# A graph network kernel: the batch loop written out, keys without a mask, and one PSUM copy for keys and features

## What was changed

The batch loop becomes a plain sequence of steps, and semaphore counts become constants. Some increments of the semaphore `settled`, which nothing waits for, go. The keys lose the factor that set them to zero where there is no edge: the gathered adjacency is zero there, so such a match adds zero. Row ends are kept in one table for all batches, from which their maximum is taken once at the end, in place of a running maximum. The transposed adjacency stays in a ring of six buffers, in place of two buffers and two further copies (`adjL`, `adjM`). Keys and features of a pair of tiles leave PSUM in one copy.

```diff
         def steps(eng, step):
-            for n in range(-5, 12):
-                step(Batch(0, n))
-            with eng.Fori(3, NB // 4 - 2) as k:
-                for c in range(4):
-                    step(Batch(k, c))
-            for n in range(NB - 8, NB + 8):
-                step(Batch(0, n))
+            for n in range(-5, NB + 8):
+                step(Batch(n))
...
-        Ksb = sb("Ksb", [P, 2, 2, P])
-        Gsb = [sb(f"Gsb{k}", [P, T]) for k in range(4)]
+        KG = [sb(f"KG{k}", [P, TILES, 2, P]) for k in range(4)]
...
-                wait(act, S["w_d"], TILES * b.n + 2 * (h - 1))
-                a(Ksb[:, (b.p2 + h) % 2], psT[:, k:k + 2, 0, :], ACT.Copy)
                 if t == 1:
+                    wait(act, S["w_d"], TILES * (b.n - 3))
                     wait(act, S["msg_d"], TILES * (b.n - 3))
-                a(Gsb[b.p4][:, (t - 1) * P:(t + 1) * P].rearrange("p (k n) -> p k n", k=2), psT[:, k:k + 2, 2, :],
-                  ACT.Copy).then_inc(S["gc_d"], 1)
+                a(KG[b.p4][:, t - 1:t + 1, :, :], psT[:, k:k + 2, 0:3:2, :], ACT.Copy).then_inc(S["gc_d"], 1)
...
-                            v.scalar_tensor_tensor(parts[q.pp][:, k, 0, :], rank[:, k, :],
-                                                   oo[q.pp][:, 0, k:k + 1], maskT[:, k, :],
-                                                   ALU.add, ALU.mult).then_inc(S["key_d"], 1)
-                    if t == 6:
-                        wait(dve, S["most_d"], c)
-                        v.tensor_tensor(most[:, :], most[:, :], oo[q.pp][:, 1, :], ALU.max)\
-                         .then_inc(S["most_d"], 1)
+                            v.tensor_scalar(parts[q.pp][:, k, 0, :], rank[:, k, :], oo[:, 0, c, k:k + 1], None,
+                                            ALU.add).then_inc(S["key_d"], 1)
...
-                        v.tensor_copy(adjT[q.pp][:, :, :], psA).then_inc(S["adjT_d"], 1)
+                        v.tensor_copy(adjT[c % RING][:, :, :], psA).then_inc(S["adjT_d"], 1)
...
-                    g.tensor_scalar(maskT[:, :, :], aT, 0.0, 0.0, ALU.is_equal, ALU.is_equal).then_inc(S["maskT_d"], 1)
...
-                    g.tensor_copy(adjM[r.pp][:, :, :], adjL[r.pp][:, :, :]).then_inc(S["adjM_d"], 1)
...
-                    g.tensor_copy(adjL[r.pp][:, :, :], adjT[r.pp][:, :, :]).then_inc(S["adjL_d"], 1)
```

More of the change, by code:

```diff
@@ L47 @@
 LIMIT = T
+RING = 6
 C_ID, C_U, C_US, C_TC, C_NO = 0, P, 2 * P, 3 * P, 3 * P + TILES
@@ L57, with __init__ @@
 class Batch:
-    def __init__(self, k, c):
-        self.k, self.c = (0, 4 * k + c) if isinstance(k, int) else (k, c)
-        self.static = isinstance(k, int)
+    def __init__(self, n):
+        self.n = n
     def __add__(self, d):
[L65 to L69, removed]
+        return Batch(self.n + d)
     @property
     def pair(self):
-        return self.c // 2 if self.static else 2 * self.k + self.c // 2
+        return self.n // 2
     @property
     def half(self):
-        return self.c // 4 if self.static else self.k + self.c // 4
+        return self.n // 4
     @property
     def p4(self):
-        return self.c % 4
+        return self.n % 4
     @property
     def p2(self):
-        return self.c % 2
+        return self.n % 2
     @property
     def pp(self):
-        return (self.c // 2) % 2
+        return (self.n // 2) % 2
     def within(self, nb):
-        return not self.static or 0 <= self.c < nb
+        return 0 <= self.n < nb
 def wait(eng, sem, count):
-    if not (isinstance(count, int) and count <= 0):
+    if count > 0:
         eng.wait_ge(sem, count)
@@ L161, in build @@
         parts = [sb(f"parts{k}", [P, 2, 5, P], F32R) for k in range(2)]
-        adjT = [sb(f"adjT{k}", [P, 2, P]) for k in range(2)]
+        adjT = [sb(f"adjT{k}", [P, 2, P]) for k in range(RING)]
         rfb = [sb(f"rfb{k}", [P, 2, P]) for k in range(2)]
@@ L166, in build @@
         maskN = sb("maskN", [P, 2, P], BF16)
-        maskT = sb("maskT", [P, 2, P], BF16)
         deg = sb("deg", [P, 2], BF16)
-        oo = [sb(f"oo{k}", [P, 2, 2]) for k in range(2)]
-        most = sb("most", [P, 2])
+        oo = sb("oo", [P, 2, NB // 2, 2])
         Qend = sb("Qend", [P, T], F16)
@@ L190, in build @@
         xb = sb("xb", [P, 2, P])
-        adjL = [sb(f"adjL{k}", [P, 2, P]) for k in range(2)]
-        adjM = [sb(f"adjM{k}", [P, 2, P]) for k in range(2)]
         yT = sb("yT", [P, 2, P])
@@ L235, in build @@
             bn1_d mv1_d rs1_d nm1_d h1_d h1Tp h1T_d rfp rf_d rfhi rfS_d rfb_d adjQ_d
-            adjTp adjT_d ahi adjS_d maskN_d maskT_d rank_d rank_c deg_d offs_d oo_d key_d most_d
+            adjTp adjT_d ahi adjS_d maskN_d rank_d rank_c deg_d offs_d oo_d key_d
             Qe_d Qb_d Q_d kx_d w_d et_d erow_d dsq_d gau_d x_d ex_d hid_d gw_d gc_d msg_d y_mm
-            yT_d dp ds_d abs_d dexp_d dln_d dsp_d ep xb_d adjL_d adjM_d x2_d bn2_d mv2_d rs2_d nm2_d h2_d
+            yT_d dp ds_d abs_d dexp_d dln_d dsp_d ep xb_d x2_d bn2_d mv2_d rs2_d nm2_d h2_d
             ve1_d ng1_d ve2_d ng2_d settled hn_p1 hn_c1 hn_p2 hn_c2 z_p zs_d zabs_d zexp_d zln_d zsig_d zgate_d
@@ L272, in last_pair @@
         def last_pair(o):
-            return o.static and o.c == NB - 2
+            return o.n == NB - 2
         def steps(eng, step):
-            for n in range(-5, 12):
-                step(Batch(0, n))
-            with eng.Fori(3, NB // 4 - 2) as k:
-                for c in range(4):
-                    step(Batch(k, c))
-            for n in range(NB - 8, NB + 8):
-                step(Batch(0, n))
+            for n in range(-5, NB + 8):
+                step(Batch(n))
         BANK_USES = [[("e", lambda b: b + -E_STEP, "x2_d", 1, 1), ("z2", lambda b: b + -Z2_STEP, "zs_d", 2, 2),
@@ L319, in load_x @@
                 wait(sp, S["h1_d"], 2 * q.pair - 2)
-                settle(sp, S)
                 sp.dma_start(xin[q.pp][:, :, :], x[bass.ds(q.n, 2)].rearrange("b n d -> n b d"))\
@@ L332, in step @@
             def step(b):
-                if b.static and b.c == -5:
-                    load_x(Batch(0, 0))
+                if b.n == -5:
+                    load_x(Batch(0))
                     sp.dma_start(cst[:, :], packed).then_inc(S["w_in"], 16)
@@ L337, in step @@
                     load_adj(b + 4)
-                if b.static and b.c == -4:
+                if b.n == -4:
                     sp.dma_start(iota[:, :], slots.to_broadcast((P, T))).then_inc(S["iota_in"], 16)
@@ L387, in _ @@
             pe.wait_ge(S["w_done"], 2)
-            pe.wait_ge(S["w_cast"], 7)
+            pe.wait_ge(S["w_cast"], 6)
             def first_product(e, c):
@@ L394, in first_product @@
                     rows, pairs = e.n + 2, e.pair + 2 + e.p2
-                    pe.wait_ge(S["erow_d"], min(rows, NB) if e.static else rows)
-                    pe.wait_ge(S["oo_d"], min(pairs, NB // 2) if e.static else pairs)
+                    pe.wait_ge(S["erow_d"], min(rows, NB))
+                    pe.wait_ge(S["oo_d"], min(pairs, NB // 2))
                 wait(pe, S["ex_d"], 2 * e.n + c)
@@ L443, in rows_and_offsets @@
                 m, q = b + -1, prep_pair(b)
-                wait(pe, S["oo_d"], min(q.pair, NB // 2) if b.static else q.pair)
+                wait(pe, S["oo_d"], min(q.pair, NB // 2))
                 if m.within(NB):
@@ L488, in rest_products @@
                     pe.wait_ge(S["h2_d"], 2 * d + 2)
-                    pe.wait_ge(S["adjM_d"], d + 1)
+                    pe.wait_ge(S["adjT_d"], d + 1)
                     bank_free(pe, b, "hn1")
-                    both(lambda k: mm(psA[:, k, :], hs[0][:, k, :], adjM[s.pp][:, k, :])).then_inc(S["hn_p1"], 1)
+                    both(lambda k: mm(psA[:, k, :], hs[0][:, k, :], adjT[s.pair % RING][:, k, :])).then_inc(S["hn_p1"], 1)
                 s, d = b + -Z1_STEP, (b + -Z1_STEP).pair
@@ L499, in rest_products @@
                     bank_free(pe, b, "hn2")
-                    both(lambda k: mm(psA[:, k, :], hs[1][:, k, :], adjM[s.pp][:, k, :])).then_inc(S["hn_p2"], 1)
+                    both(lambda k: mm(psA[:, k, :], hs[1][:, k, :], adjT[s.pair % RING][:, k, :])).then_inc(S["hn_p2"], 1)
                 s, d = b + -Z2_STEP, (b + -Z2_STEP).pair
@@ L512, in step @@
             def step(b):
-                if b.static and b.c == FLAGS_STEP + 1:
+                if b.n == FLAGS_STEP + 1:
                     pe.wait_ge(S["flags_d"], 1)
@@ L523, in step @@
                         read = TILES * b.n + t - 2
-                        wait(pe, S["w_d"], min(read, TILES * NB) if b.static else read)
+                        wait(pe, S["w_d"], min(read, TILES * NB))
                     if e.within(NB):
@@ L549, in _ @@
             v = nc.vector
-            v.memset(most[:, :], 0.0).then_inc(S["w_cast"], 1)
             v.memset(half_c[:, :], 0.5).then_inc(S["w_cast"], 1)
@@ L561, in _ @@
             v.tensor_copy(wT[:, 4, :], psA[:, 0, :]).then_inc(S["w_done"], 1)
-            dve.wait_ge(S["w_cast"], 7)
```

(53 more changed lines are left out.)

## The program it belongs to

```python
# x, adj: (64, 128, 128) float32
h = relu(layernorm(x))
g = exp(coeff * (adj[..., None] - offsets) ** 2)          # 64 offsets per edge
Wf = (ssp(g @ W1.T + b1) @ W2.T + b2) * adj[..., None]
y = einsum('bjf,bijf->bif', h @ Wa.T, Wf * adj[..., None])
x = x + ssp(y @ Wd1.T + bd1) @ Wd2.T + bd2
h = relu(layernorm(x))
for _ in range(2):
    h = silu((adj @ h) @ W + b)
out = x + h
```

## Baseline

| | |
|---|---|
| median of 3 runs | 847.87 us |
| span of the profiled execution | 847.2 us |
| TensorE matmul (PE) busy | 776.8 us, 92% |
| TensorE weight load (PEld) busy | 671.6 us, 79% |
| VectorE (DVE) busy | 702.2 us, 83% |
| ScalarE (ACT) busy | 691.4 us, 82% |
| GpSimd (POOL) busy | 546.8 us, 65% |
| mean granted TensorE clock | 0.979 |

### One profiled run, no edit

The page is one execution under the profiler, slowest core; times in us unless marked ns, Lnnn a source line. Parts: engine busy times, 40 slices in busy tenths (PEclk is TensorE's granted clock), DMA queues, the critical chain, the costliest instruction groups (busy, mean ns, idle before and its releaser), DMA issues. The chain is left out here.

```text
span 847.2 us, 24819 instructions
## 1 busy us (share of the span) xinstructions
PE 776.8 (92%) x5638; PEld 671.6 (79%) x5638; DVE 702.2 (83%) x2898; ACT 691.4 (82%) x1697; POOL 546.8 (65%) x803
## 2 busy tenths in 40 slices
PE   2799999999999999999999999999999999999972
PEld 1578888888888888888888888888888888888762
DVE  3768888898888889888888988888898888888652
ACT  2577889888888988889898888989888898888853
POOL 4756766766686676668767666876766687665210
PEclk9889999999999999999999999999999999999995
DMA  3111110111111011111101211110111111101100
GB/s 102 30 51 51 52 56 27 57 59 44 47 56 56 25 53 56 46 45 56 56 27 52 56 47 44 56 56 28 51 56 48 43 57 52 43 27 45 51 7 12
DMA packets 46814, 39.87 MB, mean 47 GB/s; under 512 B 4784, under 2 KB 38192, under 8 KB 46768
## 3 DMA queue, kind: packets, MB, share of 16 engines
q1 hardware_dynamic: 46768, 39.35, 15.7%
HBM read 34.81 MB, written 4.52 MB: 46 GB/s over the span
## 5 line engine op out<-in xcount | busy, mean ns | idle before, releaser
L381 PE MATMUL psT<-parts,Q 128*128 128x384 f32 (+1 forms) x1280 | 271.1, 335 | 12.3 <-DVE Wsc L584 5.7
L584 DVE SCALAR_TENSOR_TENSOR Wsc<-Ksb,cst,psT 128x128 f32<-128x128 f32 x640 | 196.1, 344 | 71.9 <-ACT Gsb L842 69.2
L960 POOL TENSOR_TENSOR Q<-Qbeg,Qend 128x640 fp32r<-128x640 f16 x128 | 182.3, 1445 | 58.1 <-DVE Qbeg L606 32.1
L381 PEld LDWEIGHTS psT<-wT,hid 128*128 128x128 f32 x1280 | 168.5, 190 | 57.0 <-issue 56.1
L381 PEld LDWEIGHTS psT<-parts,Q 128*128 128x128 f32 x1280 | 194.6, 193 | 21.6 <-issue 14.0
L381 PE MATMUL psT<-wT,hid 128*128 128x128 f32 x1280 | 208.1, 285 | 1.1 <-DVE msg L592 0.7
L381 PE MATMUL psY<-Wsc,msg 128*128 128x128 f32 x1280 | 196.7, 276 | 0.0
L592 DVE SCALAR_TENSOR_TENSOR msg<-psT,eT,Gsb 128x128 f32<-128x128 f32 x640 | 193.8, 344 | 1.6 <-PE psT L381 1.2
L381 PEld LDWEIGHTS psY<-Wsc,msg 128*128 128x128 f32 x1280 | 170.9, 192 | 1.6
L942 POOL TENSOR_SCALAR tt<-mv 128x2 f32<-128x2 f32 x64 | 25.5, 398 | 193.7 <-DVE mv L574 191.4
L839 ACT ACTIVATE Ksb<-psT 128x256 f32<-128x256 f32 x320 | 122.5, 383 | 16.5 <-PE psT L381 14.0
(11 more groups left out here) (96 smaller groups left out, 1351.9 us busy)
## 6 DMA issues: line engine op xcount, KB each, us to landing
eb<-edge_values SPq DMA_DIRECT2D x128, 160.0 KB, 3.1
xin<-in_x SPq DMA_DIRECT2D x32, 128.0 KB, 2.4
adjin<-in_adj SPq DMA_DIRECT2D x32, 128.0 KB, 2.7
xpost<-in_x SPq DMA_DIRECT2D x32, 128.0 KB, 2.7
out<-res SPq DMA_DIRECT2D x32, 128.0 KB, 2.6
edge_values<-erow SPq DMA_DIRECT2D x64, 5.0 KB
cst<-in_packed SPq DMA_DIRECT2D x1, 582.5 KB, 4.2
iota<-in_slots SPq DMA_DIRECT2D x1, 320.0 KB, 5.7
```

Of the source, the lines that this page charges most:

```text
L381: return nc.tensor.matmul(o, a, b, start=start, stop=stop)
L584: v.scalar_tensor_tensor(Wsc[b.p4][:, t * P:(t + 1) * P], Ksb[:, (b.p2 + c) % 2, t % 2, :], tcol[:, t:t + 1], psT[:, bank(b, t), 1, :], AL ...
L960: g.tensor_tensor(Q[m.p2][:, part], Qbeg[:, part], Qend[:, part], ALU.subtract)\
```

## Expected

TensorE was taken to set the pace mid-run. Its wait for rf (12 to 17 us), the loop (2 us), and smaller waits and ends (2 us) gave about 848 - 18 = 830 us, range 814 to 843 us.

## Timing with the edit

Faster: a run takes 2.3% less time than it did.

The kernel after takes 827.85 us (median of 4 runs, 826.86 to 829.80) against 847.88 us before. The ratio is 0.9769, with a 95% interval from 0.9755 to 0.9783: 2.3% faster, some 20 us. The profiled execution after took 829.80 us, with a span of 827.4 us.

The account below looks back on a forecast made before the run.

Parts of the forecast that it names:

- three terms of its sum: Gains on TensorE: 12 to 17 us from its wait for rf, 2 us from the loop, 2 us from smaller waits and ends.
- the loop: Batch loop written out: next to nothing gained, 0 to 4 us, entered in the sum as 2 us.
- TensorE's wait for `rf`: TensorE waiting for ScalarE's copy of rf, 23.2 us in 27 waits: about half to three quarters goes, 12 to 17 us.
- the rest: TensorE's smaller waits and the ends of the run: 2 us gained together.
- The step that failed: TensorE mid-run: busy 60.45 of 63 us written out, 61.05 in the loop, so one speed and 0 to 4 us gained.
- The step through ScalarE's copy of `rf`: Odd step: four pairs finished before the copy bring it 0.4 to 0.5 us earlier, cutting TensorE's wait by 12 to 17 us.
- The direction of the copy: Merged PSUM copy on ScalarE: about 655 ns, 120 ns less than two, 38 us over 320 pairs; VectorE waits less.
- The light parts: Simpler VectorE key operation, no running maximum, less GpSimd work: little reaches TensorE directly; smaller waits and ends put at 2 us.
- The way to the other side: TensorE full and hiding the relief, longer code stalling 44 former loop batches some 0.2 us each: about 856 us; slower given 0.06.

## Afterwards

### Why the time was right and its reasons were not

The predicted 830 us lies 2 us from the measured 827.85 us and the range held it. None of the three terms of its sum held: the loop was worth 9.6 us and not 2 us, TensorE's wait for `rf` gave 2.3 us and not 12 to 17 us, and the rest, put at 2 us, was worth some 10 us (4.6 us for the merged copy by another way, 5.7 us for the lighter work). Their errors cancelled, so that the total came out is luck.

**The main cause is the batch loop, which the prediction priced at 0 to 4 us.** With the loop written out alone the kernel took 837.64 us against 847.26 us, ratio 0.9885 (0.9867 to 0.9902): 9.6 us of the 20 us. Next to the merged copy it is worth some 7 us (841.01 us with the merged copy alone, 833.76 us with both), still the largest single part. The step that failed was to compare TensorE's busy time and its number of matmuls in two stretches of 63 us, 455 in written-out code and 454 in the loop, and to conclude that both run at one speed. The loop costs 2%, or 9 matmuls of such a stretch, and other stretches of the same loop held 446 to 459, because a stretch of five batches cuts the pairs of batches at different places. The distance between the same matmul of batches four apart shows the cost at once: 49.38 us in the loop, 48.39 us written out, 48.06 us in the kernel after. At a turn of the loop TensorE starts its next expansion (the product with Q that brings keys, adjacency and features into PSUM) 0.75 us after a scatter in place of 0.38 us, and its taken branch is 0.2 us long; in the interval behind the turn another expansion starts 0.64 us after its scatter in place of 0.37 us. In a loop of twice the length, stretches without a turn still took 0.27 us more for four batches than written-out code, which leaves about 0.72 us for each turn of the short loop.

**The step through ScalarE's copy of `rf` failed.** ScalarE copies `rf`, the projected features of a pair of batches, out of PSUM in every second step, the odd one. TensorE waited 23.2 us for it in 27 waits, and 12 to 17 us of that were to go, because four shorter copies would let `rf` come 0.4 to 0.5 us earlier. The wait only fell to 20.9 us. In the kernel after, ScalarE's timeline of an odd step, from `zgate` (a part of the second layer) to `rf`:

```profile
337.94 0.42 ACT L745 ACTIVATE zgate<-zsig 128x256 f32<-128x256 f32 x1 [1.29 <-DVE zsig L562]
338.26 0.40 ACT L722 ACTIVATE dabs<-ds 128x256 f32<-128x256 f32 x1
338.57 0.92 ACT L716 ACTIVATE hid<-ex,half_c 128x768 f32<-128x768 f32 x1
339.39 0.40 ACT L725 ACTIVATE dexp<-dabs 128x256 f32<-128x256 f32 x1
339.70 0.67 ACT L712 ACTIVATE ex<-psX,cst 128x512 f32<-128x512 f32 x1
340.27 0.58 ACT L765 ACTIVATE KG<-psT 128x512 f32<-128x512 f32 x1
340.75 0.38 ACT L816 ACTIVATE rf<-psM 128x256 f32<-128x256 f32 x1
```

ScalarE stands idle for 1.29 us ahead of `zgate`, for VectorE's `zsig` (1.16 us before the change). What the copies ahead of it save goes into that idle time, and only one merged copy stands between it and `rf`.

**The direction of the copy was right and its size on ScalarE was not.** The prediction took the copy at about 655 ns and the gain at 120 ns a pair, 38 us of ScalarE's time in all. The copy took 590 ns, and still ScalarE's busy time fell by only 19.9 us, 62 ns a pair, since the two copies had overlapped: the second began 0.27 us after the first. That VectorE would wait less for the copy was right for the copy itself: the wait is 92.3 us with the two copies put back and 68.4 us with the merged one. It stood at 69.2 us before the change, so the other parts had lengthened it as much. What the merged copy is worth to the kernel came by another way than rf. VectorE frees the PSUM bank sooner, and one expansion in every two batches starts 0.13 us earlier. With the two copies put back the kernel took 832.69 us, ratio 0.9823 against 0.9769: about 4.6 us.

**The light parts counted for more than was allowed.** The smaller waits and the ends were put at 2 us. The whole change has 5.7 us more than the written-out loop and the merged copy together (833.76 us, ratio 0.9836). Putting the mask back gave 830.55 us, some 2.3 us of that, though its interval overlaps a little with that of the kernel after. It left the middle of the run as it was; the 1.0 us that its trace shows lay at the start. The rest was not told apart among the ring, the table and the increments.

**The way to the other side did not happen in this form.** Longer code was to stall the former loop batches by 0.2 us each, a size that came from no row. The code brought in by DMA grew from 0.52 to 1.33 MB, and four written-out batches took 48.0 to 48.3 us throughout the middle. Code stalled TensorE only where a loop of eight steps in place of four jumped back. It has four taken branches of about 5 us, each with a stretch behind it in which TensorE's granted clock was 0.50, and four batches with such a turn took 56.11 us against 48.66 us without: that kernel took 869.73 us, ratio 1.0270 (1.0253 to 1.0287). The Trainium skill, "Runtime: NRT & Kernel Launch", section "Instruction fetch mechanics", states both: straight code is fetched ahead, and a taken branch out of the window waits for a fetch. Both agree with these runs.

### What to carry to other kernels

To price a loop, measure the distance between the same instruction some batches apart, inside and outside the loop; busy time and counts in a fixed stretch hide 2%. Before adding up what shorter instructions free on an engine, look at when the next instruction starts, and at the next place where the engine waits for another: savings ahead of that wait are lost in it. A right total is not yet a right reason: here each reason needed a kernel of its own.

### What was not expected of the hardware

A loop with twice the body and less than half the turns was slower: TensorE's taken branch took 4.8 to 5.1 us in place of 0.2 us, while ScalarE's stayed at 45 ns. Behind the 5 us in which TensorE idled, its granted clock stood at 0.50 (1.2 GHz), so a turn cost 7.45 us and not 5 us. The short body, with which the code brought in by DMA stayed at 0.52 MB, was cheap to repeat; the long one was not, at 1.73 MB. Two neighbouring ScalarE copies from PSUM of 0.42 and 0.43 us took 0.70 us together, and the instruction after them began 0.53 us after the first.
